# Routed experts of at most 32 rows: weights as the moving operand on four column tiles

### What is the reference?

```python
scores = x @ W_hash.T
buckets = jnp.mod(jnp.floor(scores * 8.0).astype(jnp.int32), 64)
flat_e = buckets[:, :2].reshape(-1)
C = 320
...
buf = jnp.zeros((64, C, 256)).at[flat_e, pos_c].add(...)      # rows of each expert
h = gelu(jnp.einsum('ecd,edf->ecf', buf, W1) + b1[:, None, :], approximate=False)   # F = 1024
y = jnp.einsum('ecf,efd->ecd', h, W2) + b2[:, None, :]
out = jnp.where(valid, y[flat_e, pos_c], 0.0).reshape(T, 2, 256).mean(axis=1)
```

### Which lines change?

There are now three classes. Experts of at most 32 rows (tiny) have a path of their own: up takes 32 columns of rows as the stationary operand and streams the weights in four column tiles, which leaves 32-row blocks of the hidden layer on four groups of partitions; VectorE transposes them in 32x32 blocks from PSUM and adds the bias, and ScalarE makes one GELU of 256 elements a partition instead of eight of 320. Down streams W2 in four column tiles, each summing a quarter of the F blocks, and VectorE adds the four. Filling, loading and sending of rows go down to 32. Experts of 33 to 128 rows take the split path that before only wide ones took; their up still goes over 320 columns, their down over one block of rows in place of three. VectorE's loop is now over pairs of experts, with the place in the ring in a register, and w1 is split ahead of the hidden parts. The diff, cut to its core:

```diff
+    TINY = 32
+    TILES = P // TINY
+    NONE = 3
...
+                def some(rows):
+                    sp.dma_start(rows_hbm[bass.ds(expert(j, u) * STRIDE + n, rows), :],
+                                 spare_hbm[bass.ds(n, rows), :]).then_inc(filled[u], 16)
+                with sp.If(n < TINY + 1):
+                    some(TINY)
+                with sp.Else():
+                    some(FILL)
...
+                def tiny():
+                    sp.dma_start(xr[0:TINY, u, 0, :], rows_hbm[bass.ds(row, TINY), :]).then_inc(xr_loaded[u], 32)
...
-                    sp.wait_ge(S["down_done"], i + 2)
+                    sp.wait_ge(S["down_done"], 2 * i + 4)
...
-                    body(CAP)
+                    with pool.If(n < P + 1):
+                        body(P)
+                    with pool.Else():
+                        body(CAP)
...
+            def gelus(j, u, c):
                 i = U * j + u
                 bias = bass.ds(expert(j, u), 1)
                 if not (is_first(j) and u < 2):
 
-                    act.wait_ge(S["down_done"], i)
-                for f in range(JF):
-                    if f % 2 == 0:
-                        act.wait_ge(S["hid_ps"], JF * i + f + 2)
-                    nc.scalar.activation(h[:, u % 2, f, :], ps[:, H_BANK + f % H_BANKS, 0:CAP], ACT.Gelu,
-                                         bias=eb1_t[:, f, bias]).then_inc(S["gelu_done"], 1)
+                    act.wait_ge(S["down_done"], 2 * i)
+                passed(act)
+
+                def tiny():
+
+                    act.wait_ge(S["h_parts"], 4 * i + 4)
+                    nc.scalar.activation(h[:, u % 2, :, 0:TINY], h_pre[:, u % 2, :, :],
+                                         ACT.Gelu).then_inc(S["gelu_done"], JF)
+
+                def more():
+                    for f in range(JF):
+                        if f % 2 == 0:
+                            act.wait_ge(S["hid_ps"], JF * i + f + 2)
+                        nc.scalar.activation(h[:, u % 2, f, :], ps[:, H_BANK + f % H_BANKS, 0:CAP], ACT.Gelu,
+                                             bias=eb1_t[:, f, bias]).then_inc(S["gelu_done"], 1)
+                split_at(act, c, tiny, 1, more)
...
+            class_step(nc.vector.tensor_scalar(class_no[:, 0:E], count[:, :], float(TINY), None, ALU.is_gt), 2)
+            class_step(nc.vector.scalar_tensor_tensor(out=class_no[:, 0:E], in0=count[:, :], scalar=float(P),
+                                                      in1=class_no[:, 0:E], op0=ALU.is_gt, op1=ALU.add), 3)
...
+            def hidden_parts(unit, c):
+                i, odd = unit.i, unit.odd
+
+                def buffers_free():
+                    if not (isinstance(i, int) and i < 2):
+
+                        dve.wait_ge(S["down_done"], 2 * i)
+
+                def tiny():
                     dve.drain().then_inc(S["w2_lo"], 2)
-                    dve.drain().then_inc(S["h_parts"], 4)
-
-                def wide():
+                    buffers_free()
+
+                    dve.wait_ge(S["hid_ps"], JF * i + JF)
+                    nc.vector.transpose(h_pre[:, odd, :, :].rearrange("p f r -> p (f r)"),
+                                        ps[:, H_BANK, 0:JF * TINY]).then_inc(S["h_parts"], 2)
+
+                    dve.wait_ge(S["h_parts"], 4 * i + 2)
+                    nc.vector.tensor_tensor(h_pre[:, odd, :, :], h_pre[:, odd, :, :],
+                                            eb1_t[:, :, bass.ds(unit.expert, 1)].to_broadcast([P, JF, TINY]),
+                                            ALU.add).then_inc(S["h_parts"], 2)
...
+            def w1_split(unit, c):
+                i, odd = unit.i, unit.odd
+
+                def tiny():
                     dve.drain().then_inc(S["w1_parts"], 4)
...
+            def rows_out(unit, c):
+                i, odd = unit.i, unit.odd
+
+                def tiny():
+                    up_done(i)
                     dve.wait_ge(S["xt_ps"], i + 1)
-                    nc.vector.tensor_copy(xt_hi[:, u % 2, :, :], XT_BANKS[:, :, 0:CAP]).then_inc(S["xt_parts"], 1)
+                    nc.vector.tensor_copy(xt[:, odd, :, :], XT_BANKS[:, :, 0:TINY]).then_inc(S["xt_parts"], 2)
...
+                    for t in range(TILES):
+                        if t:
+                            dve.wait_ge(S["y_sums"], (TILES - 1) * i + t)
+                        last = nc.vector.scalar_tensor_tensor(
+                            out=results[0:TINY, 0, :], in0=y_bank(0, P)[t * TINY:t * TINY + TINY, :],
+                            scalar=rows[0:TINY, 0, WEIGHT:WEIGHT + 1],
+                            in1=results[0:TINY, 0, :] if t else y_bias[0:TINY, 0, :], op0=ALU.mult, op1=ALU.add)
+                        last.then_inc(*((S["y_sums"], 1) if t < TILES - 1 else (S["y_made"], 1)))
...
+            with dve.Fori(0, E // 2) as step:
+                word = nc.values_load_multi_w_load_instructions(
+                    half_classes[0:1, bass.ds(step, 1)], engines=(mybir.EngineType.DVE,), min_val=0,
+                    max_val=4**4 - 1)[1][0]
+                c = [(word >> (2 * n)) & 3 for n in range(4)]
+                for n in range(2):
+                    w1_split(Unit(step, n + 2), c[n + 2])
+                    hidden_parts(Unit(step, n + 1), c[n + 1])
+                    rows_out(Unit(step, n + 2), c[n + 2])
+                    results_out(Unit(step, n), c[n])
...
-                def narrow():
+                def tiny():
                     pe.wait_ge(w1_loaded[u], 16 * (j + 1))
                     pe.wait_ge(S["xt_parts"], 2 * i + 2)
-                    for f in range(JF):
-                        bank_free(f)
-                        for k in range(KD):
-                            last = nc.tensor.matmul(ps[:, H_BANK + f % H_BANKS, 0:P], w1_sb[:, u, k, half(f)],
-                                                    xt[:, u % 2, k, :], start=(k == 0), stop=(k == KD - 1))
-                        last.then_inc(S["hid_ps"], 1)
-
-                def wide():
+                    bank_free(0)
+                    for k in range(KD):
+                        for t in range(TILES):
+                            cols = w1_sb[:, u, k, :].rearrange("p (f t r) -> p f t r", f=JF, t=TILES)[:, :, t, :]
+                            last = nc.tensor.matmul(ps[t * TINY:t * TINY + TINY, H_BANK, 0:JF * TINY],
+                                                    xt[:, u % 2, k, :], cols, start=(k == 0), stop=(k == KD - 1),
+                                                    tile_position=(0, t * TINY))
+                    last.then_inc(S["hid_ps"], JF)
...
             def down(j, u, c):
                 i = U * j + u
 
-                def narrow():
+                def tiny():
                     pe.wait_ge(w2_loaded[u], 16 * (j + 1))
+                    pe.wait_ge(S["gelu_done"], JF * i + JF)
 
                     pe.wait_ge(S["y_made"], i + 1)
+                    for half in range(JF // TILES):
+                        for t in range(TILES):
+                            f = half * TILES + t
+                            last = nc.tensor.matmul(y_bank(0, P)[t * TINY:t * TINY + TINY, :], h[:, u % 2, f, 0:TINY],
+                                                    w2_sb[:, u, f, :], start=(half == 0), stop=(half == JF // TILES - 1),
+                                                    tile_position=(0, t * TINY))
+                    last.then_inc(S["down_done"], 2)
+
+                def rows_of(at, m):
                     for f in range(JF):
-                        pe.wait_ge(S["gelu_done"], JF * i + f + 1)
-                        last = nc.tensor.matmul(y_bank(0, P), h[:, u % 2, f, 0:P], w2_sb[:, u, f, :],
-                                                start=(f == 0), stop=(f == JF - 1))
-                    last.then_inc(S["down_done"], 1)
-
-                def wide():
+                        if at == 0 and f % (JF // 2) == 0:
+                            pe.wait_ge(S["w2_lo"], 2 * i + f // (JF // 2) + 1)
+                            pe.wait_ge(S["h_parts"], 4 * i + 2 * f // (JF // 2) + 2)
+                        for n, (hp, wp) in enumerate(((h_hi, w2_hi[:, u % 2]), (h_hi, w2_lo[:, u]),
+                                                      (h_lo, w2_hi[:, u % 2]))):
+                            last = nc.tensor.matmul(y_bank(at, m), hp[:, u % 2, f, at * P:at * P + m],
+                                                    wp[:, f, :], start=(f == 0 and n == 0),
+                                                    stop=(f == JF - 1 and n == 2))
+                    return last
+
+                def more():
 
                     pe.wait_ge(S["y_made"], i + 1)
-                    for at, m in blocks(CAP):
-                        for f in range(JF):
-                            if at == 0 and f % (JF // 2) == 0:
-                                pe.wait_ge(S["w2_lo"], 2 * i + f // (JF // 2) + 1)
-                                pe.wait_ge(S["h_parts"], 4 * i + 2 * f // (JF // 2) + 2)
```

(133 more changed lines are left out.)

57 lines of the change are left out of this document (26 added, 31 removed).

### What did one profiled run look like?

The page is one execution under the profiler, slowest core; times in us unless marked ns, Lnnn a source line. Parts: engine busy times, 40 slices in busy tenths (PEclk is TensorE's granted clock), DMA queues, the critical chain, the costliest instruction groups (busy, mean ns, idle before and its releaser), DMA issues.

```text
span 1158.0 us, 25592 instructions
## 1 busy us (share of the span) xinstructions
PE 1039.9 (90%) x7009; PEld 956.3 (83%) x7010; DVE 677.2 (58%) x1673; ACT 528.4 (46%) x1053; POOL 406.4 (35%) x428
## 2 busy tenths in 40 slices
PE   6689998998999428999999999999999999999994
PEld 5578887887888328889898898988999999999994
DVE  2398899889989732533533543453665655665541
ACT  3255555555555214444544544354444534444441
POOL 2035555555655530221222122122243332343322
PEclk9799999999999859999999999999999999999998
DMA  9623342233222025988987988898878787888831
GB/s 313 204 79 105 100 145 83 69 95 94 65 59 78 26 60 175 276 260 259 312 265 237 321 260 252 261 302 270 252 222 250 227 252 200 246 226 241 242 73 16
DMA packets 157494, 216.32 MB, mean 187 GB/s; under 512 B 11928, under 2 KB 138133, under 8 KB 156448
## 3 DMA queue, kind: packets, MB, share of 16 engines
q1 hardware_dynamic: 137184, 195.86, 51.4%
q0 software_dynamic: 20288, 20.20, 10.2%
HBM read 186.52 MB, written 51.85 MB: 206 GB/s over the span
## 4 chain that ended last, share of the span: by engine, by line
PE 69%; DVE 11%; issue 6%; ACT 4%; SPq 3%; DVEq 3%; DMA 1%; POOL 1%; ACTq 0%; POOLq 0%
PE ps L1211 17%; PE ps L1182 13%; PE ps L1169 11%; PE ps L1041 9%; PE ps L1052 8%; PE ps L1197 7%; ACT h L645 3%; DVEq L977 2%; PE ps L1150 2%; DVE rows L785 2%; DVE prod L792 2%; DVE h_hi L957 2%; DVE adj_lo L724 2%; SPq L281 1%; DVE stats L694 1%
## 5 line engine op out<-in xcount | busy, mean ns | idle before, releaser
L510 POOL DMA_INDIRECT out_dram<-y_out,row_i x108 | 195.3, 1809 | 534.8 <-DVE y_out L1013 336.1
L645 ACT ACTIVATE h<-ps,eb_t 128x320 f32<-128x320 f32 x512 | 237.2, 523 | 276.8 <-PE ps L1169 223.7
L1013 DVE SCALAR_TENSOR_TENSOR y_out<-ps,xr,y_bias 128x256 f32<-128x256 f32 x108 | 48.1, 479 | 214.6 <-PE ps L1211 166.0
L1169 PEld LDWEIGHTS ps<-xt,w_sb 128*128 128x128 f32 x1344 | 158.4, 193 | 15.9 <-issue 14.7
L432 POOL DMA_INDIRECT expert_rows<-payload,slot x128 | 135.6, 1059 | 101.9 <-DVE payload L864 37.5
L1169 PE MATMUL ps<-xt,w_sb 128*128 128x128 f32 x1344 | 164.1, 281 | 6.0 <-DVE xt L976 5.9
L1197 PE MATMUL ps<-w_sb,h 128*128 128x256 f32 x672 | 154.0, 382 | 2.7 <-ACT h L645 2.7
L1211 PE MATMUL ps<-w_hi,h_hi 128*128 128x256 f32 (+1 forms) x528 | 150.8, 286 | 4.8 <-issue 3.8
L1211 PE MATMUL ps<-w_lo,h_hi 128*128 128x256 f32 (+1 forms) x528 | 149.1, 282 | 2.5 <-issue 2.5
L1211 PE MATMUL ps<-w_hi,h_lo 128*128 128x256 f32 (+1 forms) x528 | 148.6, 281 | 0.0
L1197 PEld LDWEIGHTS ps<-w_sb,h 128*128 128x128 f32 x672 | 124.3, 190 | 20.9 <-ACT h L645 5.0
(11 more groups left out here) (131 smaller groups left out, 1882.3 us busy)
## 6 DMA issues: line engine op xcount, KB each, us to landing
w_sb<-in_L_ffn_W_dram SPq DMA_DIRECT2D x128, 1024.0 KB, 6.8
expert_rows<-spare_rows SPq DMA_DIRECT2D x64, 195.0 KB, 4.3
x_in<-in_x_dram SPq DMA_DIRECT2D x16, 512.0 KB, 6.3
adj_in<-in_adj_dram SPq DMA_DIRECT2D x16, 512.0 KB, 5.3
eb_bc<-in_L_ffn_b_dram SPq DMA_DIRECT2D x64, 128.0 KB, 4.9
out_dram<-x SPq DMA_DIRECT2D x16, 512.0 KB, 3.6
xr<-expert_rows SPq DMA_DIRECT2D x22, 260.0 KB
xr<-expert_rows SPq DMA_DIRECT2D x42, 130.0 KB
```

Of the source, the lines that this page charges most:

```text
L510: nc.gpsimd.indirect_dma_start(out=out, out_offset=bass.IndirectOffsetOnAxis(ap=row_i[0:m, u, c:c + 1], axis=0), in_=y_out[0:m, u, c, :], ...
L645: nc.scalar.activation(h[:, u % 2, f, :], ps[:, H_BANK + f % H_BANKS, 0:CAP], ACT.Gelu, bias=eb1_t[:, f, bias]).then_inc(S["gelu_done"], 1)
L1013: last = nc.vector.scalar_tensor_tensor(out=y_out[0:m, u, at, :], in0=y_bank(at, m), scalar=xr[0:m, u, at, WEIGHT:WEIGHT + 1], in1=y_bias[ ...
L1169: last = nc.tensor.matmul(ps[:, H_BANK + f % H_BANKS, 0:P], w1_sb[:, u, k, half(f)], xt[:, u % 2, k, :], start=(k == 0), stop=(k == KD - 1))
```

### How fast was the old version?

| what | value |
|---|---|
| time, median of three runs | 1160.78 us |
| the profiled execution's own time | 1160.03 us |
| its span | 1158.0 us |
| TensorE busy (matmuls) | 1039.9 us (90%) |
| VectorE busy | 677.2 us (58%) |
| ScalarE busy | 528.4 us (46%) |
| GpSimd busy | 406.4 us (35%) |
| DMA | 216.32 MB |
| narrow experts (copies of xt, L976) | 42 |
| wide experts (casts of xt_hi, L992) | 22 |
| GELU of one block (L645), 512 of them | 523 ns |
| result of one block (L1013), 108 of them | 479 ns |

### What happened to the run time?

The kernel now needs 2.8% more time.

The changed kernel takes 1194.02 us, the median of four runs (1190.26 to 1196.84); beside it the kernel before took 1160.23 us. The ratio is 1.028, with a 95% interval of 1.026 to 1.030: 34 us slower, where 1060 us was forecast.

The account below looks back on a forecast made before the run. TensorE was taken as the bound, DMA close behind. First 38 experts 325 in place of 406 us, last 24 about 265 in place of 290, together some 105 us less, a few given back to clock: 1060 us, range 1015 to 1145.

Parts of the forecast that it names:

- The column tiles overlap, and a tiny expert costs TensorE 2.5 to 3 us in place of 8: Tiny experts' matmuls: four column tiles at once take 1.8 us, with starts and transposes 2.5 to 3 us.
- 35 tiny experts, 7 middle, 22 wide, estimated from bell-shaped scores: Expert classes: of 42 narrow experts, 35 have at most 32 rows and 7 lie between, estimated from hash scores.
- TensorE's sum falls from 700 to some 530 us: TensorE's work over 64 experts: from about 700 to some 530 us, a fall that cannot all arrive.
- The first 38 experts then go at the pace of DMA, 8.5 us each, 325 us in all: First 38 experts, few wide: DMA sets about 8.5 us each, 325 in place of 406 us.
- its 406: The time in us that the prediction set for the first 38 experts before the change.
- VectorE enters as a small term in the second half (265 us in place of 290), by its added work: Last 24 experts, half wide: TensorE and VectorE, with added splits and sums, take about 265 in place of 290 us.
- The middle experts cost 16 us: Seven experts on the split path: about 10.3 us of TensorE each in place of 8, +16 us.
- A few us given back to clock drops: Where TensorE waits, the clock drops and takes back a few of the some 105 us gained.
- The way to a slower time: column tiles one after another, a longer chain, VectorE stalls, the middle experts: Tiny experts save only transposes; chain, VectorE stalls and 16 us of middle experts give about 1180 us; chance of slower 0.11.
- The longer chain: Tiny experts' path through TensorE, VectorE, ScalarE, VectorE, in which they lose time in the slower case; no separate size given.

### Why was the prediction wrong?

The main cause: TensorE saved what was forecast and then stood still behind VectorE. Over the expert stage its idle time grew from 39 to 172 us, 128 us of it waits for VectorE's copies of rows, and the clock that fell meanwhile stretched the rest by about 65 us; together 198 us, more than the 180 us that the tiny path saved. The middle experts' longer path added 18 us of TensorE's work.

- *The column tiles overlap, and a tiny expert costs TensorE 2.5 to 3 us in place of 8.* Right. Up and down take 1.07 us each, in place of 3.6 and 3.65.
- *35 tiny experts, 7 middle, 22 wide, estimated from bell-shaped scores.* Right: the trace has 35, 7 and 22.
- *TensorE's sum falls from 700 to some 530 us.* Right as a sum at full clock. Its groups take 598 us in place of 695, of which about 65 are the lower clock; without that it is 533 us.
- *The first 38 experts then go at the pace of DMA, 8.5 us each, 325 us in all.* Wrong, and this is the step that failed: they took 440 us, 11.6 each, beside 392 before. DMA was taken as the next bound because it was 0.94 busy; the share of no other engine came near. But an engine can bound without being busy: VectorE works its list in order, and each part waits for TensorE and then makes it wait. In one window DMA fell from 0.94 to 0.74 and TensorE from 56.2 to 41.3 us busy, while VectorE was busy for 26 of 58 us. A round of three tiny experts and a wide one took 43.5 us, beside 41.0 before. Three changes to VectorE's list, with TensorE's work as it was, bear it out, beside the 1194.0 us measured: without three of the four sums of each tiny expert the kernel took 1164.9 us, though more through a higher clock than through shorter waits (12 us less idle time); without VectorE's subtraction for the low part of w1 1161.4 us; and with two pieces of the list in another order, the same work throughout, 1308.9 us. What no run separates is how much of the waits comes from VectorE's new loop over pairs of experts, in which the engine stands still for 29.5 us, in 27 places, ahead of the splits of w1 with no releaser in the profile. The sum also had a slip of its own: 38 experts at the 9.7 us that it read off one window are 367 us and not its 406, so by its own rate DMA gave some 42 us and not 81.
- *VectorE enters as a small term in the second half (265 us in place of 290), by its added work.* Close where it was put, but VectorE was counted as work and not by its order. A pair of a tiny and a wide expert took 22.8 us there, the mean of eleven, beside 24.8 before: a gain of about 22 us in place of 25. The loss lay in the first half, where no VectorE term stood at all. There 3.8 us of splitting w1 had been hidden under a narrow down of 3.7 us, and the tiny down of 1.07 us no longer covers it: 12 waits, 67 us in all, 11 of them in the first half. Likewise 2.3 us of splitting a wide expert's hidden layer had run under a narrow down, and now leave 2.5 us open ahead of 24 tiny ups, 61.5 us in all, in the second half too. The Trainium skill, "TensorEngine Tiling (Array Packing)", section "PSUM Bottleneck", warns that tiling speeds up TensorE and not the clearing of PSUM; this case agrees in part: taking away three of the four sums that read a tiny expert's results out of PSUM gave 29 us back, but of the 5.5 us of VectorE work behind which the next rows waited in a wait of 7.13 us, 3.8 us are the split of w1, which reads no PSUM.
- *The middle experts cost 16 us.* Right as TensorE's own work (18 us), too small as what they cost the kernel. On the tiny path in their place, which leaves out their rows from 33 on, the kernel took 1154.6 us, 39 us less than the 1194.0 measured; by TensorE's rows alone the same comparison would give 7 x (10.3 - 2.6) = 54 us, so part of it hides in waits that are there anyway. The 39 us are more than the 34 us of the loss, so those seven experts alone can decide the sign of the result: without their longer path the change comes out 0.5% faster than the kernel before. They don't explain the 134 us between forecast and measurement. What they cost beside the plain path isn't known: with the seven back on it the kernel took 1324.9 us, with 180 us of new waits of TensorE.
- *A few us given back to clock drops.* Too small by a factor of ten. The granted clock was 0.81 in a window where it had been 1.00, and the down of a wide expert took up to 11.5 us in place of 8.7. With some 65 us of filler matmuls behind the tiny downs the kernel became 22 us faster, at 1172.4 us.
- *The way to a slower time: column tiles one after another, a longer chain, VectorE stalls, the middle experts.* It gave 1180 us, near the 1194.0 measured, and a slower time had a chance of 0.11. Its first condition didn't hold, so the nearness is luck: the tiny path saved its 180 us, and the last two conditions, VectorE's stalls above all, cost far more than was set down for them. The longer chain counted for little: waits that ended with a tiny expert's GELU come to 10.6 us in four places.

### What carries over to other kernels?

When one stage on the critical engine is made several times shorter, look for what used to run underneath it on the other engines, in the order of their lists, and ask what covers it now; shares of busy time don't show this, a walk through one period of the timeline does. Count also what the freed engine's standing still does to its clock for the work that hasn't changed. And where small and large pieces of work alternate, look at the lookahead (here two experts, with VectorE's split of the large one in line between the pieces of the small ones): a deeper one could spread the large one's side work over the small ones. No run here tried that.

### What did the runs show of the hardware?

- More work made the kernel faster: 140 added fp32 matmuls, four of them in about 2 us behind each tiny down, raised the granted clock from 0.889 to 0.937 over the span and took 22 us off. Between the two levels of 1.2 and 2.4 GHz, the starts of the matmuls of a wide down lie 0.22 or 0.12 us apart.
- Over 870 to 1110 us, where TensorE stood still for 2.5 us ahead of each tiny up and hardly anywhere else, the granted clock was 0.93 on the mean, and the wide downs took 8.7 to 11.0 us. With filler work in those gaps it was 1.00.
- A third path in TensorE's loop, run for seven experts only, went with 146 packets of the instruction queue in place of 9 and with 180 us in which TensorE waited for nothing that the profile shows; the kernel took 1324.9 us in place of 1194.0. That the instruction queue is the cause wasn't tested by itself.
